# Attention and mixture of experts on one core: first-layer expert weights read from DRAM for each block, in place of an on-chip set copied by VectorE

**Trace summary.** The page is one execution under the profiler, slowest core; times in us unless marked ns, Lnnn a source line. Parts: engine busy times, 40 slices in busy tenths (PEclk is TensorE's granted clock), DMA queues, the critical chain, the costliest instruction groups (busy, mean ns, idle before and its releaser), DMA issues. The chain is left out here.

```text
span 2318.9 us, 54344 instructions
## 1 busy us (share of the span) xinstructions
PE 2105.4 (91%) x15890; PEld 1102.7 (48%) x15891; DVE 1576.7 (68%) x2896; ACT 1325.1 (57%) x2547; POOL 543.5 (23%) x697
## 2 busy tenths in 40 slices
PE   6969999999967999898998999999999999899987
PEld 5449999999961233333333333333333333333325
DVE  7752222222207998897998988989989889898703
ACT  1521111111110487787787877877878778787871
POOL 1432222222231003113131130220321312214121
PEclk9979999999985799999999999999999999999988
DMA  9631111111101012212122121221221211212143
GB/s 327 209 102 37 36 36 36 36 36 36 36 20 62 6 36 71 61 50 66 56 57 62 50 72 58 46 71 48 69 60 51 69 62 45 70 51 68 48 166 116
DMA packets 104036, 156.16 MB, mean 67 GB/s; under 512 B 18550, under 2 KB 57894, under 8 KB 103542
## 3 DMA queue, kind: packets, MB, share of 16 engines
q1 hardware_dynamic: 82614, 113.47, 14.8%
q0 software_dynamic: 16608, 35.28, 7.5%
q10 hardware_dynamic: 4576, 4.47, 0.6%
HBM read 92.73 MB, written 73.27 MB: 72 GB/s over the span
## 5 line engine op out<-in xcount | busy, mean ns | idle before, releaser
L1134 DVE TENSOR_REDUCE mxp<-psM 128x1 f32<-128x512 f32 (+2 forms) x2304 | 1310.9, 638 | 188.2 <-PE psM L1247 113.4
L1210 ACT ACTIVATE probs<-psS 128x512 f32<-128x512 f32 (+1 forms) x2192 | 1118.9, 596 | 391.9 <-PE psS L1280 355.7
L1280 PE MATMUL psS<-qa,ka 50*128 50x512 f16 (+3 forms) x2304 | 689.3, 376 | 79.4 <-ACT probs L1210 56.0
L1260 PE MATMUL psM<-ka,qa 48*128 48x512 f16 (+2 forms) x2304 | 683.3, 380 | 72.0 <-DMA ka<-qk_scratch 35.5
L1302 PE MATMUL psO<-probs,vh 128*32 128x512 f32 (+2 forms) x5056 | 601.8, 557 | 0.7 <-ACT probs L1210 0.7
L1280 PEld LDWEIGHTS psS<-qa,ka 50*128 50x128 f16 x2304 | 175.2, 94 | 544.2 <-ACT probs L1210 478.3
L1260 PEld LDWEIGHTS psM<-ka,qa 48*128 48x128 f16 x2304 | 190.9, 94 | 332.7 <-DVE mxp L1134 249.5
L828 PEld LDWEIGHTS psH<-xgT,w_now 128*128 128x128 f32 x2272 | 266.3, 193 | 3.6
L770 DVE COPY xgT<-psX 128x256 f32<-128x256 f32 x71 | 30.2, 425 | 348.6 <-PE psX L816 348.6
L828 PE MATMUL psH<-xgT,w_now 128*128 128x128 f32 x2272 | 266.6, 276 | 0.0
L1302 PEld LDWEIGHTS psO<-probs,vh 128*32 128x32 f32 x5056 | 129.0, 109 | 139.9 <-issue 100.2
(11 more groups left out here) (148 smaller groups left out, 1185.4 us busy)
## 6 DMA issues: line engine op xcount, KB each, us to landing
o_scratch<-oT SPq DMA_DIRECT2D x128, 256.0 KB, 4.5
w_sb<-w SPq DMA_DIRECT2D x16, 1024.0 KB, 7.1
o_scratch<-o_scratch POOLq DMA_DIRECT2D x45, 256.0 KB, 4.0
y_scratch<-wv SPq DMA_DIRECT2D x71, 128.0 KB, 1.7
qa<-qk_scratch SPq DMA_DIRECT2D x116, 64.0 KB
ka<-qk_scratch SPq DMA_DIRECT2D x116, 64.0 KB
w_sb<-x SPq DMA_DIRECT2D x8, 512.0 KB, 4.8
xn_scratch<-w_sb ACTq DMA_DIRECT2D x8, 512.0 KB, 5.2
```

Of the source, the lines that this page charges most:

```text
L1134: dve.tensor_reduce(mxp[:, i, c:c + 1], psM[:, slot, 0:tile_width(tile)], AX, ALU.max).then_inc(m_done, 1)
L1210: act.activation(probs[u % 2][:, m, 0:w], psS[:, n % RING, 0:w], ACT.Exp).then_inc(exp_done, 1)
L1260: ins = pe.matmul(psM[:, slot, 0:w], qa[jg][rows, i * P:(i + 1) * P], ka[jg][rows, c * CH:c * CH + w], start=True, stop=not diagonal, tile ...
L1280: ins = pe.matmul(out_at[:, col:col + w], ka[j][rows, kb * P:(kb + 1) * P], qa[j][rows, (qt + 1) * CH - w:(qt + 1) * CH], start=True, stop ...
```

**Timings so far.**

| what | value |
| --- | --- |
| median of 3 runs (lowest, highest) | 2318.71 us (2317.96, 2323.64) |
| profiled execution, its own time | 2320.77 us |
| its span | 2318.9 us |
| PE busy | 2105.4 us, 91% |
| DVE busy | 1576.7 us, 68% |
| ACT busy | 1325.1 us, 57% |
| POOL busy | 543.5 us, 23% |
| stage_tokens | 0 to about 65 us |
| stage_queries | about 65 to 152 us |
| stage_experts | about 152 to 668 us |
| DVE copies of first-layer weights (L763) | 71, 87.5 us in all, 1233 ns each |
| second matmuls of the layer pair (L839), each | 379 ns |

**Task.**

```python
def _L0_ffn_ref(x, router_w, w1, w2):
    ...
    N = B * T
    x_flat = x.reshape(N, H)
    C = max(1, int(CAP_FACTOR * N / E * K))        # 1280 places for each expert
    probs = jax.nn.softmax(x_flat @ router_w.T, axis=-1)
    top_v, top_i = jax.lax.top_k(probs, K)         # K = 2 of E = 8 experts
    top_v = top_v / jnp.sum(top_v, axis=-1, keepdims=True)
    ...
        h = jax.nn.gelu(jnp.einsum('ech,ehf->ecf', expert_in, w1), approximate=False)   # 256 -> 1024
        y = jnp.einsum('ecf,efh->ech', h, w2)                                           # 1024 -> 256
    ...
x = L0_attn_hidden_states
xn = _layernorm(x, axis=-1)
x = x + _L0_attn_ref(xn, ...) + _L0_ffn_ref(xn, ...)
```

**Change tried.**

`w1_sb`, its eight loads in `stage_tokens` and VectorE's copies are gone. In `stage_experts` the SyncE queue reads the number of the block's expert and loads that expert's 1 MB from DRAM into `w1_now`, once for each of the 71 blocks, on the same queue that stores the results.

```diff
@@ stage_tokens
-                    for e in (0, 1):
-                        sp.dma_start(w1_sb[:, :, e, :], w1_dram[e]).then_inc(w1_loaded, 16)
                     with sp.Fori(1, NCH // 2) as i:
                         for j in (0, 1):
...
-                            sp.dma_start(w1_sb[:, :, bass.ds(2 * i + j, 1), :].rearrange("p k e f -> p (k e) f"),
-                                         w1_dram[bass.ds(2 * i + j, 1)].rearrange("e p k f -> (e p) k f")).then_inc(w1_loaded, 16)
@@ stage_experts, SyncE
-                    with sp.Fori(0, NI) as i:
+                    def load_w1(n, j, used=None):
+
+                        expert = sp.value_load(expert_of[0:1, bass.ds(n, 1)], min_val=0, max_val=E - 1)
+                        if used is not None:
+
+                            wait_apart(sp, "sp", h_in_psum, START + used + 1)
+                        sp.dma_start(w1_now[j][:], w1_dram[bass.ds(expert, 1)].rearrange("e p k f -> (e p) k f")).then_inc(w1_here[j], 16)
+
+                    def store_y(n, j):
+
+                        wait_apart(sp, "sp", y_ready, START + n + 1)
+                        sp.dma_start(y_dram[bass.ds(n * P, P), :], y_sb[j]).then_inc(y_stored[j], 16)
+
+                    load_w1(0, 0)
+                    load_w1(1, 1)
+                    with sp.Fori(0, NI - 1) as i:
                         for j in (0, 1):
-
-                            sp.wait_ge(y_ready, START + 2 * i + j + 1)
-                            sp.dma_start(y_dram[bass.ds((2 * i + j) * P, P), :], y_sb[j]).then_inc(y_stored[j], 16)
+                            load_w1(2 * i + j + 2, j, 2 * i + j)
+                            store_y(2 * i + j, j)
+                    load_w1(NB - 1, 0, NB - 3)
+                    store_y(NB - 3, 0)
+                    store_y(NB - 2, 1)
@@ stage_experts, VectorE
-                    def w1_copy(n, j, first=False):
-
-                        expert = dve.value_load(expert_of[0:1, bass.ds(n, 1)], min_val=0, max_val=E - 1)
-                        if not first:
-
-                            dve.wait_ge(h_in_psum, START + n - 1)
-                        dve.tensor_copy(w1_now[j][:], w1_sb[:, :, bass.ds(expert, 1), :].rearrange("p k e f -> p k (e f)")).then_inc(w1_ready, 1)
-
...
-                    dve.wait_ge(w1_loaded, START + 16 * E)
-                    w1_copy(0, 0, first=True)
-                    w1_copy(1, 1, first=True)
-
...
-                            w1_copy(2 * i + j, j)
                             x_copy(2 * i + j, j)
-                    w1_copy(NB - 1, 0)
@@ stage_experts, TensorE
-                    def first(n, j, start=False):
+                    def first(n, i, j, start=False):
...
-                        pe.wait_ge(w1_ready, START + n + 1)
+                        pe.wait_ge(w1_here[j], START + 16 * i + 16)
```

More of the change, by code:

```diff
@@ L220, in build @@
         weights = ctx.enter_context(ExitStack())
-        w1_sb = sb("w1_sb", [P, KD, E, F], scope=weights)
         w2_sb = sb("w2_sb", [P, E, KF, D], scope=weights)
@@ L234, in build @@
         w2_dram = w2.rearrange("e (k p) d -> e p k d", p=P)
-        w1_loaded = sem("w1_loaded")
         w2_loaded = sem("w2_loaded")
@@ L714, in stage_experts @@
                 x_turned, xgT_ready = sem("x_turned"), sem("xgT_ready")
-                w1_ready, h_in_psum, hT_ready = sem("w1_ready"), sem("h_in_psum"), sem("hT_ready")
+                w1_here, h_in_psum, hT_ready = sems("w1_here"), sem("h_in_psum"), sem("hT_ready")
                 y_in_psum, y_ready, y_stored = sem("y_in_psum"), sem("y_ready"), sems("y_stored")
@@ L845, in _ @@
                     turn_x(1, 0, 1)
-                    first(0, 0, start=True)
-                    first(1, 1, start=True)
+                    first(0, 0, 0, start=True)
+                    first(1, 0, 1, start=True)
                     turn_x(2, 1, 0)
@@ L851, in _ @@
                     second(0, 0, 0)
-                    first(2, 0)
+                    first(2, 1, 0)
                     turn_x(3, 1, 1)
@@ L856, in _ @@
                         for j in (0, 1):
-                            first(2 * i + j + 1, 1 - j)
+                            first(2 * i + j + 1, i + j, 1 - j)
                             turn_x(2 * i + j + 2, i + 1, j)
                             second(2 * i + j, i, j)
-                    first(NB - 2, 1)
+                    first(NB - 2, NI - 1, 1)
                     turn_x(NB - 1, NI, 0)
                     second(NB - 3, NI - 1, 0)
-                    first(NB - 1, 0)
+                    first(NB - 1, NI, 0)
                     second(NB - 2, NI - 1, 1)
```

**Outcome.**

| | median of the runs | profiled span |
| --- | --- | --- |
| before | 2318.99 us (4 runs, 2317.96 to 2323.64) | 2318.9 us |
| after | 2343.62 us (4 runs, 2339.06 to 2343.75) | 2341.9 us |

What follows compares the result with a forecast made beforehand. The prediction took TensorE to bound the expert stage, one block each 7.25 us. Its sum was 2318.7 us plus 3 for the start, less up to 1 for the token stage, about 2321; it predicted 2322 us, range 2317 to 2344.

Steps and rivals of the forecast that it cites:

- likeliest case: Whole kernel: 2322 us, no change by 0.3%, with chance 0.54 for within 0.3%.
- second case: Expert stage: the load needs 5.6 us and is 0.6 us late; 21 us more, 2342 us; slower in all 0.43.
- VectorE's copies gain nothing: Expert stage: VectorE's 1.23 us weight copy lies in its idle time, so taking it away gains nothing by itself.
- Loads gone from the token stage gain at most 1 us: Token stage: the loads that leave it gain at most about 1 us, since VectorE paces that stage.
- The load just fits: Expert stage, each block: 5.0 us from load issue to first(n+3), about 4.8 us needed for the 1 MB load.
- Half of a late load returns in every block: Expert stage: a load 0.6 us late costs 0.3 us a block, x 70 = 21 us.
- The start costs 3 us: Expert stage's start: two loads travel beside the gathers that TensorE already waits for, taken as 3 us.

**Why the prediction was wrong in its likeliest case, and what made the load late.**

The prediction gave 2322 us as the likeliest, no change by 0.3%, and named a late load, at 2342 us, as the strongest way to slower. Measured were 2343.6 us against 2319.0 (ratio 1.0088, interval 1.0056 to 1.012). The range held it; the likeliest case did not come. The load was late, as the second case says, but not for the reason given there, that it needs 5.6 us: none from 180 to 640 us took more than 5.2.

**Main cause.** In the steady loop of the expert stage the 1 MB load for block n+3 stands in SyncE's queue behind the store of block n, and in every second block, where the loop's jump back delays its issue further, it lands about half a microsecond too late for TensorE. That costs 15.35 us from the first matmul of first to the stage's last copy (532.42 us against 517.07). With only the order of load and store in the queue exchanged, this stretch took 517.60 us and the kernel 2326.8 us. With the traffic doubled on top of that it took 517.79 us. So these 15 us were lost to the moment of the request and not to the traffic.

**VectorE's copies gain nothing: right.** VectorE did 87.7 us less, and the span grew. TensorE had been without idle time in this stage, so only a wait of TensorE counts here.

**Loads gone from the token stage gain at most 1 us: right.** The expert stage began 0.74 us earlier.

**The load just fits: wrong; this is the step that failed.** The prediction allowed 5.0 us from the issue of the load to the moment when TensorE wants the weights, and 4.8 us for the load. The load took 5.0 us in the median, 4.8 to 5.2: nearly the size forecast, but the 0.2 us were the whole margin. The Trainium skill, DMA: Bandwidth & Descriptors, section Anatomy of one DMA — SWDGE (gpsimd) path, fits a transfer issued from GpSimd as 2.0 us plus its bytes at 436 GB/s, by which 1 MB is an estimated 4.4 us; the loads here, issued from SyncE, took 0.6 us more in the median, and the measurement decides. What made the load late is the time from the store's issue to the load's: 1.2 us by the prediction (0.4 for the issue, 0.8 for reading the expert's number, both estimates; the kernel before has no such read on SyncE). Measured were 1.27 us in one block, where TensorE did not wait, and 1.76 in the next, where the loop's jump back lies between. The jump, 0.49 us, is the term that the prediction left out. Counted from the end of second(n) at 406.07 us in the trace after, the chain of the late block is 0.04 us to ScalarE, 0.37 for its copy, 0.25 to the store's issue, 1.76 to the load's issue and 4.97 to the first matmul: 7.39 us. The prediction's own sum was 6.7 us, where 6.9 were to be had. When the number was read ahead of the store, and the jump fell ahead of it too, 0.63 us remained between store and load and the stretch fell to 518.41 us: without the read and the jump the load behind the store is in time.

**Half of a late load returns in every block: right in its form.** The prediction priced 0.6 us of delay at 0.3 us a block, 21 us. The trace has two blocks in 14.90 us in place of 14.49, and 15.35 us over the stage: about 0.22 us a block. The delay came in one block of two and not in each at half size.

**The start costs 3 us: right.** The first matmul of first came 2.44 us later after the stage's beginning. TensorE's first transposes waited for the gathered tokens until 159.76 us in place of 157.20, while two 1 MB loads were under way. In three more kernels that load for each block the first matmul of first came 10.2 to 10.5 us after the stage's beginning, against 7.84 before and 8.31 in a kernel without these loads whose transposes were doubled. So the delay comes with the loads; by what they delay the gathers, no run took apart.

**What the prediction had no term for.** Attention and output, whose code the change does not touch, took 5.95 us more in the profiled execution. In six traces of kernels with the same code there they took from 1639.3 to 1648.0 us, with the shortest time in the kernel with twice the traffic and 1639.7 us in a kernel without any loads in the blocks, whose blocks were only longer. So the amount of traffic does not set this part's length, and the kernel before by itself ranged from 2313.3 to 2336.6 us in 21 runs. Whether the change adds to this part stays open: by the medians of several runs each of the four kernels with loads lies 3 to 8 us further above the kernel before than its trace accounts for up to the end of the expert stage (7.6 us in the changed kernel), and the kernel without loads does not. The agreement of 2342 with 2343.6 us is partly luck: 17 of the 23 us of span are the late load and the start, less the 0.74 us gained ahead of them. What sets that part's length stays open.

**What to carry to other kernels.**

A prefetch is as early as the last wait ahead of it in its queue, not as early as its buffer is free: put a load whose buffer is free ahead of the store that waits for later work (15 us here). When the margin of a double buffer is some tenths of a microsecond, count the register read and the loop's jump of the issuing queue as well, in the worst block of the unrolled pair, and do both ahead of the wait. An engine's copy that lies in idle time is worth nothing until it lies on the path of the engine that bounds the stage.

**What the runs showed of the hardware that was not expected.**

GpSimd's gather instruction became shorter when VectorE's copies went. Its durations from 180 to 640 us (minimum, median, maximum in ns), before and then after:

```profile
L744 POOL DMA_INDIRECT xg<-xn_scratch,gidx x63: 1376/1725/2080, 184.7 to 633.9; - x63
```

```profile
L755 POOL DMA_INDIRECT xg<-xn_scratch,gidx x62: 1025/1030/1035, 179.7 to 635.1; - x62
```

Before, a VectorE copy of 1.23 us ran beside each gather (401.68 and 402.09 us are two such starts), and the gather took 1.38 to 2.08 us; without the copy it takes 1.03 us, even with twice the weights in flight. In the trace before, too, a gather at the stage's start with no such copy beside it took 1.03 us:

```profile
159.21 1.03 POOL L744 DMA_INDIRECT xg<-xn_scratch,gidx  x1 [0.88 <-POOL gidx L742]
```

The Trainium skill, SBUF — State Buffer, section SBUF: two separate sides, says that a float32 copy within SBUF on VectorE locks GpSimd out of a shared port pair, so that GpSimd cannot write the descriptors of its transfer; the rows agree. It changed no time here, since from 180 to 640 us TensorE did not wait for the gathers.

With the load ahead of the store the 1 MB loads took 4.8 to 5.2 us, and the matmuls of first kept their mean of 275 ns; another 1 MB per block behind each load left that mean at 275 ns too. In these runs the arriving weights did not slow TensorE's matmuls.
